# Operands of q and k copied from SBUF to SBUF by small transfers, and the first batch's maxima placed between the chunks

**Profiler page.** How to read it: one execution, slowest core, us unless ns; L and a number is a source line. 1 busy time by engine, 2 the same in 40 slices (tenths; PEclk the granted TensorE clock), 3 DMA queues, 4 the chain that set the end, 5 groups by cost and what they waited for, 6 DMA issues and landing times.

```text
span 771.2 us, 8794 instructions
## 1 busy us (share of the span) xinstructions
PE 498.9 (65%) x2384; PEld 282.5 (37%) x2392; DVE 493.2 (64%) x769; ACT 298.7 (39%) x540; POOL 340.9 (44%) x250
## 2 busy tenths in 40 slices
PE   3967576776766876540599644548889843089940
PEld 2422222232332432330488522214444323068830
DVE  3994698898998997686133269638878357013312
ACT  2677543434343442130244122127777722034410
POOL 9500399999999996137100177200000025600025
PEclk9796877898998898855699957559999965579975
DMA  7704145435455554113177128943350001327613
GB/s 229 246 7 75 38 99 109 96 105 121 102 108 109 100 113 97 44 58 124 46 200 203 47 63 155 181 156 43 62 68 3 3 0 62 130 69 206 171 48 95
DMA packets 71187, 76.94 MB, mean 100 GB/s; under 512 B 7584, under 2 KB 54112, under 8 KB 70896
## 3 DMA queue, kind: packets, MB, share of 16 engines
q1 hardware_dynamic: 60944, 68.39, 37.3%
q0 software_dynamic: 2048, 4.20, 1.9%
q10 hardware_dynamic: 8160, 3.93, 1.7%
HBM read 58.77 MB, written 17.60 MB: 99 GB/s over the span
## 4 chain that ended last, share of the span: by engine, by line
PE 36%; DVE 18%; POOL 15%; DMA 11%; issue 10%; SPq 5%; ACT 4%; POOLq 0%; DVEq 0%; ACTq 0%
PE pb L1408 8%; PE pb L1416 7%; DMA scr<-bc_rows 6%; DVE xn L842 4%; PE pb L1340 4%; POOL xs L526 4%; POOL big L532 4%; PE pb L1511 4%; POOL modrow L495 3%; PE pb L1497 3%; DVE hT L919 3%; PE pb L1317 2%; DVE big L865 2%; POOL scr L495 2%; DVE stats L830 1%
## 5 line engine op out<-in xcount | busy, mean ns | idle before, releaser
L690 ACT ACTIVATE pb<-big,aneg 128x510 f32 x128 | 83.0, 680 | 127.3 <-DVE hT L919 67.9
L495 POOL TENSOR_TENSOR scr<-big,scr 128x1024 f32<-128x1024 f32 x32 | 74.8, 2349 | 69.9 <-DVE big L903 59.6
L532 POOL DMA_INDIRECT big<-ys,posi x32 | 31.0, 970 | 153.3 <-DMA ys<-big 144.1
L714 ACT ACTIVATE scr<-pb,big 128x256 f32<-128x256 f32 x120 | 50.0, 470 | 125.0 <-PE pb L1408 124.5
L1178 DVE TENSOR_REDUCE mx<-pb 128x4 f32<-128x1024 f32 x64 | 77.0, 1215 | 25.2 <-PE pb L1480 25.0
L793 ACT ACTIVATE scr<-pb 128x512 f32<-128x512 f32 x128 | 71.2, 592 | 37.4 <-PE pb L1497 35.9
L919 DVE TENSOR_TENSOR_SCAN hT<-pb,modrow 128x1024 f32<-128x1024 f32 x32 | 72.7, 2279 | 10.3 <-POOL modrow L495 10.3
L919 DVE TENSOR_TENSOR_SCAN scr<-pb,scr 128x1024 f32<-128x1024 f32 x32 | 72.8, 2282 | 8.6 <-POOL scr L495 8.4
L1340 PE MATMUL pb<-xn,ident 128*128 128x512 f32 x128 | 71.7, 701 | 9.3 <-POOL xn L487 9.3
L495 POOL TENSOR_TENSOR modrow<-big,scr 128x1024 f32<-128x1024 f32 x32 | 74.7, 2353 | 0.0
L1340 PE MATMUL pb<-scr,ident 128*128 128x512 f32 x128 | 67.6, 660 | 2.8 <-POOL scr L487 1.7
(11 more groups left out here) (197 smaller groups left out, 901.6 us busy)
## 6 DMA issues: line engine op xcount, KB each, us to landing
scr<-bc_rows SPq DMA_DIRECT2D x64, 256.0 KB, 5.0
big<-in_blob SPq DMA_DIRECT2D x30, 515.5 KB, 3.8
modrow<-bc_rows SPq DMA_DIRECT2D x24, 256.0 KB, 3.6
big<-qk_parts SPq DMA_DIRECT2D x32, 192.0 KB, 5.6
modrow<-mod_rows SPq DMA_DIRECT2D x2, 2048.0 KB, 7.2
xs<-big SPq DMA_DIRECT2D x4, 960.0 KB, 8.8
big<-xs SPq DMA_DIRECT2D x30, 128.0 KB, 3.6
ys<-big ACTq DMA_DIRECT2D x30, 128.0 KB, 3.6
```

Source lines behind the costliest of these rows:

```text
L495: nc.gpsimd.tensor_tensor(dBu[n % 4], u[:, :, ts(c, CH)], bsb[n % 4].unsqueeze(1).to_broadcast([P, 2, CH]), ALU.mult).then_inc(s("dBu"), 1)
L532: nc.gpsimd.indirect_dma_start(out=yall[:, t * P:(t + 1) * P], out_offset=None, in_=ys_d[k], in_offset=bass.IndirectOffsetOnAxis(ap=posi[: ...
L690: nc.scalar.activation(dA[n % 2][:, h, :, 1:L], dlt[:, h, ts(c, CH)].rearrange("p (b l) -> p b l", b=2)[:, :, 1:L], ACT.Exp, scale=aneg[:, ...
L714: nc.scalar.activation(h1[m][:, f, :], pb[1 + f // 2][:, (f % 2) * ET:(f % 2 + 1) * ET], func, bias=blob[m][:, O_B1 + f:O_B1 + f + 1]).the ...
```

**Old kernel.**

- time, median of 3 runs: 771.24 us (770.17 to 772.0)
- the profiled execution, own time: 772.99 us
- its span in the profile: 771.2 us
- mean granted clock of TensorE: 0.799
- TensorE (PE) busy: 498.9 us, 65%
- VectorE (DVE) busy: 493.2 us, 64%
- ScalarE (ACT) busy: 298.7 us, 39%
- GpSimd (POOL) busy: 340.9 us, 44%

**Reference program.**

```python
def _L1_attn_ref(x, Wq, bq, Wk, bk, Wv, bv, Wo, bo):
    H = 16; hd = D // H            # hd = 8
    scale = math.sqrt(hd)
    q, k, v = proj(Wq, bq), proj(Wk, bk), proj(Wv, bv)
    scores = jnp.einsum('bqhd,bkhd->bhqk', q, k) / scale
    scores = scores + bias[None, :, None, :]        # alibi, fixed
    attn = jax.nn.softmax(scores, axis=-1)
    out = jnp.einsum('bhqk,bkhd->bqhd', attn, v).reshape(B, L, D)
    return jnp.einsum('bld,ed->ble', out, Wo) + bo
...
h = _layernorm(x, axis=-1) * (1 + ca) + sa
x = x + ga * _L1_attn_ref(h, ...)
```

**Modification.** The store of the parts to memory and the loads from it are dropped. `load_qk` now copies straight from the parts in SBUF to the operands in SBUF, one transfer for each slot (6), parity of heads (2) and operand (q, k). Each transfer has 64 source partitions of 512 bytes. All eight sets of parts stay in SBUF, in eight places instead of four. The first four batches are loaded one after the other ahead of the first maxima. The computation of the first batch's maxima is moved between the projections of chunks 2 and 3 (its second half behind chunk 3), `v` of chunks 2 and 3 gets another PSUM bank, and GpSimd clears both `vz` buffers ahead of the first part instead of between the parts.

```diff
-            def parts_out(c):
-                for qk in range(2):
-                    j = (2 * c + qk) % 4
-                    sp.wait_ge(s("parts"), 2 * c + qk + 1)
-                    if qk == 0:
-                        for first, n in ((0, 3), (3, 2), (5, 1)):
-                            p0 = QPART[first]
-                            sp.dma_start(qk_d[qk, first:first + n, :, :, ts(c, CH)].rearrange("c d h t -> (d h) c t"),
-                                         parts[j][:, p0:p0 + 1, :].to_broadcast([P, n, CH])).then_inc(s(f"parts_out{j}"), 16)
...
             def load_qk(b):
-                m = b % RING
+                m, c = b % RING, b // 2
                 if b >= RING:
                     sp.wait_ge(s("sT"), (b - RING + 1) * H)
-                for par in range(2):
-                    r = par * P // 2
-                    sp.dma_start(qA[m][r:r + KR, :, :], qk_d[0, :, :, par::2, b * L:(b + 1) * L].rearrange("c d h l -> (c d) h l")
-                                 ).then_inc(s(f"qk_in{m}"), 16)
-                    sp.dma_start(kA[m][r:r + KR, :, :], qk_d[1, :, :, par::2, b * L:(b + 1) * L].rearrange("c d h l -> (c d) h l")
-                                 ).then_inc(s(f"qk_in{m}"), 16)
...
+                    sp.wait_ge(s("parts"), 2 * c + qk + 1)
+                    for i, part in enumerate((QPART, KPART)[qk]):
+                        for par in range(2):
+                            r = par * P // 2 + i * HD
+                            sp.dma_start((qA, kA)[qk][m][r:r + HD, :, :],
+                                         parts[2 * c + qk][par::2, part, (b % 2) * L:(b % 2 + 1) * L]).then_inc(s(f"qk_in{m}"), 16)
...
-            parts_out(0)
-            chunk_in(0)
-            load_qk(0)
-            load_qk(1)
-            parts_out(1)
-            chunk_in(1)
-            load_qk(2)
-            load_qk(3)
-            parts_out(2)
-            parts_out(3)
+            for b in range(RING):
+                load_qk(b)
             load_max(0, 0)
             load_max(0, 1)
...
+            for m in range(2):
+                clear_vz(m)
             for n in range(2 * NC):
...
-                if n == 1:
-                    clear_vz(0)
-                if n == 3:
-                    clear_vz(1)
...
@@ TensorE @@
-            for c in range(NC - 1):
-                qkv(c)
+            qkv(0)
+            qkv(1)
             pe.wait_ge(s("rows_in"), 16 * 6 * RING)
-            for n in range(AHEAD):
+            qkv(2)
+            for n in range(QUADS):
                 max_pair(n)
-                if n == 0:
-                    qkv(NC - 1)
...
+            pe.wait_ge(s("v"), 2)
+            max_T(0)
+            qkv(3)
+            for n in range(QUADS, HP):
+                max_pair(n)
+            pe.wait_ge(s("mlo"), 1)
+            max_T(1)
+            for n in range(HP, AHEAD):
+                max_pair(n)
```

More of the change, by code:

```diff
@@ L165, in build @@
         mparts = sb("mparts", [2 * 2 * QUADS, 2, 2, P], bf16)
+        parts7 = sb("parts7", [P, 3 * CH // 2])
         rden = sb("rden", [P, 4 * QUADS, 2])
@@ L173, in build @@
         bc_d = dram("bc_rows", (2 * NS, T))
-        qk_d = dram("qk_parts", (2, KR // HD, HD, H, T), bf16)
         xi = big[:, 0:2 * T].rearrange("p (h t) -> p h t", h=2)
@@ L216, in build @@
         kA = [big[:, k * T // 2:(k + 1) * T // 2].bitcast(bf16).rearrange("p (h l) -> p h l", h=HP) for k in range(RING, 2 * RING)]
-        parts = [scr[:, 8:14, :].rearrange("p a t -> p (a t)")[:, k * 3 * CH // 2:(k + 1) * 3 * CH // 2].bitcast(bf16)
-                 .rearrange("p (r t) -> p r t", r=3) for k in range(4)]
+        p_homes = [scr[:, 8:14, :].rearrange("p a t -> p (a t)")[:, k * 3 * CH // 2:(k + 1) * 3 * CH // 2] for k in range(4)] + [
+            big[:, 6 * T + k * 3 * CH // 2:6 * T + (k + 1) * 3 * CH // 2] for k in range(2)] + [
+            big[:, 5 * T + B * D:5 * T + B * D + 3 * CH // 2], parts7[:, :]]
+        parts = [v.bitcast(bf16).rearrange("p (r t) -> p r t", r=3) for v in p_homes]
         qr = [scr[:, 18, :], tmp[:, :]]
@@ L245, in build @@
         CREDITED = {
-            "Activation": "ys_out0 ys_out1 ys_out2 ys_out3 ys_out4 ln2_hT  ln0_hT f0_h2T f1_h2T t_h1",
+            "Activation": "ys_out0 ys_out1 ys_out2 ys_out3 ys_out4  ln0_hT f0_h2T f1_h2T t_h1",
             "DVE": "scan hc yg x_a t_ys t_ytT",
@@ L355, in _ @@
                     sp.dma_start(kA[m][r + KMAX:r + KEXP, :, :], a["one_rows"][3:5, par::2, :]).then_inc(s("rows_in"), 16)
-            def parts_out(c):
-                for qk in range(2):
-                    j = (2 * c + qk) % 4
-                    sp.wait_ge(s("parts"), 2 * c + qk + 1)
-                    if qk == 0:
-                        for first, n in ((0, 3), (3, 2), (5, 1)):
-                            p0 = QPART[first]
-                            sp.dma_start(qk_d[qk, first:first + n, :, :, ts(c, CH)].rearrange("c d h t -> (d h) c t"),
-                                         parts[j][:, p0:p0 + 1, :].to_broadcast([P, n, CH])).then_inc(s(f"parts_out{j}"), 16)
[L368 to L371, removed]
             def load_qk(b):
-                m = b % RING
+                m, c = b % RING, b // 2
                 if b >= RING:
                     sp.wait_ge(s("sT"), (b - RING + 1) * H)
-                for par in range(2):
-                    r = par * P // 2
-                    sp.dma_start(qA[m][r:r + KR, :, :], qk_d[0, :, :, par::2, b * L:(b + 1) * L].rearrange("c d h l -> (c d) h l")
-                                 ).then_inc(s(f"qk_in{m}"), 16)
-                    sp.dma_start(kA[m][r:r + KR, :, :], qk_d[1, :, :, par::2, b * L:(b + 1) * L].rearrange("c d h l -> (c d) h l")
-                                 ).then_inc(s(f"qk_in{m}"), 16)
-            def chunk_in(c):
-                for qk in range(2):
-                    sp.wait_ge(s(f"parts_out{(2 * c + qk) % 4}"), 48 * (1 + c // 2))
+                for qk in range(2):
+                    sp.wait_ge(s("parts"), 2 * c + qk + 1)
[4 more added lines that the diff above has]
+                                         parts[2 * c + qk][par::2, part, (b % 2) * L:(b % 2 + 1) * L]).then_inc(s(f"qk_in{m}"), 16)
             def load_max(b, half):
@@ L395, in load_max @@
                                      mparts[par * 2 * QUADS:(par + 1) * 2 * QUADS, half, r, :]).then_inc(s(f"max_in{half}"), 16)
-            parts_out(0)
-            chunk_in(0)
-            load_qk(0)
-            load_qk(1)
-            parts_out(1)
-            chunk_in(1)
-            load_qk(2)
-            load_qk(3)
-            parts_out(2)
-            parts_out(3)
+            for b in range(RING):
+                load_qk(b)
             load_max(0, 0)
             load_max(0, 1)
-            chunk_in(2)
-            chunk_in(3)
             for b in range(B):
@@ L560, in _ @@
             pool.wait_ge(s("pool_step"), own.next())
+            for m in range(2):
+                clear_vz(m)
             for n in range(2 * NC):
-                j, c = n % 4, n // 2
+                c = n // 2
                 pool.wait_ge(s("mid"), n + 1)
-                nc.gpsimd.tensor_tensor(parts[j][:, 2, :], qr[n % 2], parts[j][:, 1, :], ALU.subtract).then_inc(s("parts"), 1)
+                nc.gpsimd.tensor_tensor(parts[n][:, 2, :], qr[n % 2], parts[n][:, 1, :], ALU.subtract).then_inc(s("parts"), 1)
                 if n == 1:
-                    clear_vz(0)
-                if n == 3:
-                    clear_vz(1)
                     spread_v(0)
-                if n == 5:
                     spread_v(1)
@@ L751, in ln2_std, with modulate2, top @@
                                      ).then_inc(s("ln2_std"), 1)
[L753 to L758, removed]
+            def modulate2(c):
+                act.wait_ge(s("ln2_xT"), c + 1)
+                for b in (2 * c, 2 * c + 1):
+                    nc.scalar.activation(hT[:, b, :], pb[6][:, (b % 2) * L:(b % 2 + 1) * L], ACT.Identity, scale=modT[:, 1, 1, b:b + 1],
+                                         bias=modT[:, 1, 0, b:b + 1]).then_inc(s("ln2_hT"), 1)
+            def top(c):
                 for qk in range(2):
                     act.wait_ge(s("qkp"), 2 * c + qk + 1)
[L761 to L766, removed]
+                    nc.scalar.activation(parts[2 * c + qk][:, 0, :], pb[4 + qk][:, :], ACT.Identity, bias=ab[:, qk:qk + 1]
+                                         ).then_inc(s("top"), 1)
             def max_top(n):
@@ L801, in attn @@
                         max_top(2 * b + 3)
-            for n in range(2):
-                max_top(n)
+            ln2_std(0)
+            for c in range(NC):
+                modulate2(c)
+                if c < 2:
+                    ln2_std(c + 1)
+                top(c)
+                if c >= 2:
+                    max_top(c - 2)
+                if c == 2:
+                    ln2_std(c + 1)
+            nc.scalar.preload_act_table(ACT.Exp)
             for b in range(B):
```

(54 more changed lines are left out.)

**Forecast.** SyncE's queue, issuing every q and k transfer, was taken as the bound: 24.6 us before attention, 11.9 and 22.5 us in it, 59 us in all, less 2 us, 57 us slower: 828 us, range 806 to 848 us.

**Outcome.** The kernel now needs 7.7% more time.

| | before | after |
|---|---|---|
| time, median | 770.7 us (769.24 to 772.0, 4 runs) | 830.52 us (826.31 to 832.04, 4 runs) |
| span of the profiled execution | 771.2 us | 828.1 us |
| mean granted clock of TensorE | 0.799 | 0.78 |
| busy PE, DVE, ACT, POOL | 498.9, 493.2, 298.7, 340.9 us | 503.0, 492.8, 299.6, 340.5 us |

The ratio of after to before is 1.0767 (95% interval 1.0732 to 1.0802): about 60 us slower. No engine has noticeably more to compute. The difference is waiting.

What follows compares the result with a forecast made beforehand.

Steps and rivals of the forecast that it cites:

- The cost of one issue: On SyncE's queue: each new transfer costs 0.66 us to issue, gap of 0.04 us included, hardly depending on size.
- strongest case for a kernel that isn't slower: On SyncE's queue: 64-packet issues cost about 0.35 us, the stage before attention shrinks some 5 us, 766 us; chance of faster 0.05.
- What bound the stage ahead of attention before the change: From the first store at 464.47 to the first maxima transfer at 505.57 us: SyncE's queue was the limit.
- The start of attention: Before attention: 96 issues take 63.4 us, starting about 2.3 us later; maxima go out near 530.2, attention starts 24.6 us late.
- 2 us off: At the landing of the maxima: a quieter DMA system lands them a little sooner, 2 us subtracted from the sum.
- Moving the first maxima between the chunks: Before attention: computing the first maxima between the chunks gains nothing, because the queue arrives later still.
- Attention: In attention: batches 4 to 7 need 21.1 us of issues each; 11.9 us lost to batch 2, then 7.5 us for each of three.
- The first copy in attention: In attention: the first load for batches 4 to 7 starts 17.0 us into attention, as in the kernel before.

**Why the prediction was right.**

**The main cause.** The change turned 56 wide DMA issues (24 stores, 32 loads) into 192 small ones on one queue, and an issue costs the same at 32 KB (609 ns) as at 192 KB (614 ns). That queue also carries the row maxima on which attention waits. With the same bytes in four wide copies per batch, taken from one fixed region and so on wrong operands, the kernel took 769.45 us instead of 830.52 us; the kernel before takes 770.7 us. That run shows the cause. The number of packets is no rival: four loads of a batch before and its 24 copies after moved about as many (1,742 and 1,887 in the stretches around them, with everything else that ran there).

**The cost of one issue: right.** The prediction read it from the loads of before and from the 2 KB transfers of maxima (627 ns), with a gap of 0.04 us: 0.66 us. Measured: 63.20 us for 96, which is 0.66 us. Its strongest case for a kernel that isn't slower needed issues of about 0.35 us, and they did not occur: the minimum of all 192 was 608 ns. The first store's 0.39 us was not what a queue pays when it issues without a break.

**What bound the stage ahead of attention before the change: only half of it.** The prediction called SyncE's queue the limit there. The queue is in the chain, but the DMA engines were 0.96 busy, and the chain also runs through them and through issues that took longer than any of the new copies:

```profile
481.61 7.03 DMA qk_parts<-scr
...
503.58 1.95 SPq L370
```

The 24 stores took 392 to 1949 ns each to issue. The forecast didn't suffer: it set the length of the new issues against the measured time of the first maxima (505.57), whatever filled the stage before.

**The start of attention: right, slightly too large.** Forecast 24.6 us late, measured 22.0 us (533.84 against 511.83). GpSimd's clearings, moved ahead, were forecast to delay the first issue by 2.3 us. In the chain after they take 2.45 us (463.09 to 465.54), and the first issue came 2.2 us later. That the times of two traces agree so closely is in part luck: with the same early clearing the first issue came between 464.40 and 470.10 us in the other runs. The maxima went out at 529.91 (forecast 530.2). From there to the first matmul it took 3.9 us and not 6.3, with the DMA engines 0.18 busy instead of 0.96. The prediction had taken 2 us off for this, outside the 24.6 us.

**Moving the first maxima between the chunks: right that it gains nothing here.** In the changed kernel they wait for the queue. With the route through memory put back and the move kept, the kernel took 781.73 us, 1.0% more than before; in its chain of waits the last chunk's parts and their stores come later. With wide copies attention started at 503.2 us instead of 511.8, though the time fell by only 0.4%. That the move is what brought those 8.6 us forward, and not the missing stores, was not separated.

**Attention: right in mechanism, 2.7 us too small.** Forecast was that batches 4 to 7 need 24 copies and 8 maxima each, 21.1 us, with the next batch's maxima behind them; the rounds measured 21.25 us. The forecast loss was 11.9 us up to batch 2 (counted from 0) and 7.5 us for each of the three batches behind it, 34.4 us. By the starts of the batches, counted by their 32 score matmuls, the loss was:

| | before | after | lost | forecast |
|---|---|---|---|---|
| up to the start of batch 2 | 26.75 us | 39.56 us | 12.8 us | 11.9 us |
| from there to the start of batch 5 | 40.80 us | 64.06 us | 23.3 us | 22.5 us |
| batches 5 to 7 | 38.23 us | 39.27 us | 1.0 us | 0 |

Inside the first row two errors nearly cancel. The first copy in attention was to come at 17.0 us and came at 20.0 (553.84 − 533.84), because the prediction took the first batch's length from the kernel before. In the changed kernel the granted clock was 0.50 of full speed, the lower level of 1.2 GHz, from 534 to 548 us; in the first 13 us of attention before, it was 0.75. The 16 value matmuls took 1.86 us there and 1.04 us once the clock was full. Against that, from the first transfer of batch 2's maxima to its first matmul it took 3.8 us (569.57 to 573.40), where the forecast had 6.3. The rest of the row's miss is that batch 2 of the kernel before was taken to start after 27.2 us, twice 13.6. In the last row the granted clock is 0.52 for the first 4 us of batch 5, behind a stall.

**The sum.** 22.0 + 37.1 − 2.2 us after attention is 56.9 us by the spans; forecast was 24.6 + 34.4 − 2, which is 57 us. The measured median of 830.52 us is 2.5 us from the forecast of 828. Part of that closeness is luck. The 2 us taken off belong to the start, and bring its forecast to 22.6 us. Attention was then 2.7 us too small, and the stretch behind it, for which nothing was forecast, came out 2.2 us shorter. Why is open, as no run changed that stretch; 1.8 us of it are one group of eight matmuls in the second mixture of experts, 1.99 us where it was 3.78, at a granted clock of 1.00 instead of 0.53.

The Trainium skill, in "DMA: Bandwidth & Descriptors", section "Rules for kernel authors", says to join small transfers into a large one, as below 64 KB one pays mostly overhead. The runs agree in outcome: with 24 transfers of 32 KB per batch the kernel took 830.52 us, with four of 192 KB 769.45 us. The overhead that set the time here is 0.66 us of the issuing queue for each transfer. The same table of the Trainium skill says that spreading DMAs over the issuing engines gives no bandwidth and only saves the time of issuing. This case agrees: with half of the copies in attention issued by GpSimd, attention became 25.8 us shorter (117.1 against 142.9 us), because the time of issuing was the limit.

**What to carry to other kernels.**

Count the issues of a queue as work of an engine: number times the steady issue time in the trace (0.66 us here), compared with the length of the stage or the period of the loop. Dropping a round trip through memory pays only if the direct copies don't need many more issues; here 24 instead of 4 per batch did more harm than the DMA engines' relief did good. And look at what stands behind them in the same in-order queue: a few small transfers on the critical path (here the maxima) inherit the whole length ahead of them, and waits inside the queue count too, so a total that fits the period is not yet enough.

**What the runs showed of the hardware that was not expected.**

On SyncE's queue the issue of a DMA depended little on its size: 609 ns in the median for 32 KB, 627 ns for 2 KB, 614 ns for a load of 192 KB. It isn't a constant all the same: the four wide copies of 192 KB from SBUF to SBUF had a median of 656 ns (547 to 965), and the stores of before, with the DMA engines 0.96 busy, took 392 to 1949 ns. GpSimd issued the same 32 KB copies in 561 ns each, so it is no slower an issuer for this shape:

```profile
L555 POOL DMA_DIRECT2D big<-big x24: 561/561/712, 555.7 to 577.0; - x24
```

Waiting can have a second price on TensorE. In the trace after, one stall inside attention and what follows it:

```profile
560.00:567.00 7.00, 3.57 (x41) 1.87 (x37) 4.50 (x6) 3.45 (x7) 0.00 (x0) 0.95 0.20 51
567.00:573.00 6.00, 0.00 (x0) 0.00 (x0) 0.00 (x0) 0.00 (x0) 0.00 (x0) 0.50 0.13 32
573.00:576.00 3.00, 2.60 (x24) 1.04 (x24) 1.23 (x1) 1.08 (x2) 0.00 (x0) 0.50 0.02 3
576.00:590.00 14.00, 11.84 (x120) 5.85 (x116) 9.74 (x12) 8.75 (x18) 0.53 (x2) 0.86 0.19 50
```

The granted clock falls from 0.95 to 0.50 while TensorE has nothing to do, stays there for the first 3 us of the next batch and averages 0.86 in the 14 us after. While the queue needs 21.25 us for a batch this costs nothing, as TensorE has time left. It may cost where TensorE's work releases the next copy. In the six traces of this case, the granted clock from 6.2 to 13.2 us into attention and the start of the first copy there stand in the same order:

| kernel | granted clock | first copy, us into attention |
|---|---|---|
| before | 0.96 | 17.0 |
| route through memory put back | 0.93 | 17.2 |
| four wide copies for each batch | 0.87 | 18.1 |
| wide copies for the first four batches alone | 0.87 | 18.1 |
| copies of k in attention issued by GpSimd | 0.63 | 18.5 |
| after | 0.50 | 20.0 |

The two kernels with wide copies also have work of the last chunk beside their first batch, and no run changed the clock alone. So the clock as the reason for the 3.0 us is likely and not shown.
